# Narrower products at the causal diagonal, and one subtraction moved in the FFN

### What is the reference?

```python
q = _dequant_matmul(h, qw_q, scales_q)        # k, v alike; rope on q and k
scores = einsum('bhqd,bhkd->bhqk', q, k) / sqrt(HD)
attn = softmax(where(causal, scores, min))
ctx = einsum('bhqk,bhkd->bhqd', attn, v)
x = x + ga * _dequant_matmul(ctx, qw_o, scales_o)
h = layernorm(x) * (1 + cb) + sb
x = x + gb * ((silu(h @ W_gate.T) * (h @ W_up.T)) @ W_down.T)
```

### What does the change do?

Score chunks lose their least width of 256, so the first tile of each unit ends with a chunk of 128. In the values product the last key tile of each side takes only the right 128 columns, in front of the last product of the key tile before, which now closes the sum. For the first half of the tokens each side becomes one part instead of two. In the FFN, at the last slice of the first token half, VectorE's subtraction for the low part stands ahead of the cast of the next down weights.

```diff
             width = (first_tile(n) + 1) * P
             if width <= QB:
-                return [(0, max(width, NSMALL))]
-            return [(0, QB), (QB, max(width, QB + NSMALL))]
+                return [(0, width)]
+            return [(0, QB), (QB, width)]
...
             left, right = [(0, 0, half - 1), (0, half - 1, 2 * half - 2)], [(1, 0, half), (1, half, 2 * half)]
+            if half < TPB:
+                left, right = [(0, 0, 2)], [(1, 0, 4)]
...
                 c = slice(side * 2 * P, (side + 1) * 2 * P)
+                right = slice((2 * side + 1) * P, (side + 1) * 2 * P)
                 tiles = b * TPB + 2 * side + 2
-                for j in range(j0, j1):
+                for j in range(j0, min(j1, tiles - 1)):
                     at = j + TPB * (1 - b)
                     pe.matmul(CTX[:, c], v_hi[:, j, :], pT_hi[:, at, c], start=(j == 0), stop=False)
                     pe.matmul(CTX[:, c], v_hi[:, j, :], pT_lo[:, at, c], start=False, stop=False)
-                    mm = pe.matmul(CTX[:, c], v_lo[:, j, :], pT_hi[:, at, c], start=False, stop=(j == tiles - 1))
+                    if j == tiles - 2:
+                        pe.matmul(CTX[:, right], v_hi[:, j + 1, :], pT_hi[:, at + 1, right], start=False, stop=False)
+                        pe.matmul(CTX[:, right], v_hi[:, j + 1, :], pT_lo[:, at + 1, right], start=False, stop=False)
+                        pe.matmul(CTX[:, right], v_lo[:, j + 1, :], pT_hi[:, at + 1, right], start=False, stop=False)
+                    mm = pe.matmul(CTX[:, c], v_lo[:, j, :], pT_hi[:, at, c], start=False, stop=(j == tiles - 2))
...
+            def low_part(m):
+                s = m % 2
+                dve.wait_ge(hi_done, m + 1)
+                dve.tensor_tensor(mid_lo[s][:, :], mid[:, s, :], f32(mid_hi[s][:, :]), ALU.subtract).then_inc(lo_done, 1)
+
...
                     cast_gu(m + 2)
+                if m == MT - 1:
+                    low_part(m)
                 if m < LAST:
                     if m:
                         dve.wait_ge(down, m)
                     cast_down(m + 1)
-                dve.wait_ge(hi_done, m + 1)
-                dve.tensor_tensor(mid_lo[s][:, :], mid[:, s, :], f32(mid_hi[s][:, :]), ALU.subtract).then_inc(lo_done, 1)
+                if m != MT - 1:
+                    low_part(m)
```

More of the change, by code:

```diff
@@ L41 @@
 MT = M // P
-NSMALL = 256
 def f32(ap):
```

### Where does the old version spend its time?

One profiled execution on the slowest core, in us unless ns is written; L12 is line 12 of the kernel. 1 busy time (PEld: TensorE's weight loads), 2 busy tenths in 40 slices (PEclk: granted clock), 3 DMA queues, 4 the chain that ended last, 5 costly groups with the idle time before them and its releaser, 6 DMA issues. The chain is left out here.

```text
span 1240.7 us, 19705 instructions
## 1 busy us (share of the span) xinstructions
PE 1133.2 (91%) x6624; PEld 939.1 (76%) x6624; DVE 928.3 (75%) x1583; ACT 619.9 (50%) x1353; POOL 730.6 (59%) x561
## 2 busy tenths in 40 slices
PE   3679999999999999999999999999987888699997
PEld 3368888788778887888788878887875677588786
DVE  6768787887888788878887888788888767644434
ACT  2356556645655565556555655565554434324121
POOL 3679657866786588658855886587666433211100
PEclk9889999999999999999999999999998999899999
DMA  6222211311221123112221222122243120222222
GB/s 212 68 52 86 77 52 43 89 57 52 54 84 52 51 61 87 51 43 78 77 58 29 78 79 59 40 67 75 55 125 86 34 53 10 89 73 64 69 72 93
DMA packets 46269, 84.80 MB, mean 68 GB/s; under 512 B 7308, under 2 KB 7564, under 8 KB 46172
## 3 DMA queue, kind: packets, MB, share of 16 engines
q1 hardware_dynamic: 46172, 83.55, 23.5%
HBM read 60.33 MB, written 2.23 MB: 50 GB/s over the span
## 5 line engine op out<-in xcount | busy, mean ns | idle before, releaser
L783 ACT CAST pT_hi<-ps 128x512 fp32r<-128x512 f32 (+3 forms) x384 | 173.1, 483 | 254.9 <-PE ps L1293 191.6
L972 DVE TENSOR_TENSOR pT_lo<-ps,pT_hi 128x512 fp32r<-128x512 f32 (+3 forms) x384 | 210.3, 550 | 62.3 <-ACT pT_hi L783 60.4
L788 ACT ACTIVATE probs<-ps,neg_max 128x256 f32<-128x256 f32 (+7 forms) x256 | 192.7, 753 | 53.7 <-DVE neg_max L977 53.3
L925 DVE SCALAR_TENSOR_TENSOR acc<-ps,s_cols,acc 128x512 f32<-128x512 f32 x225 | 165.6, 746 | 62.9 <-PE ps L1367 62.7
L977 DVE TENSOR_REDUCE neg_max<-ps 128x1 f32<-128x256 f32 (+7 forms) x256 | 190.4, 744 | 20.6 <-PE ps L1284 20.6
L1332 PE MATMUL ps<-pT_hi,v_hi 128*128 128x256 f32 x640 | 194.0, 303 | 1.1 <-DVE acc L925 0.2
L1334 PE MATMUL ps<-pT_hi,v_lo 128*128 128x256 f32 x640 | 180.3, 282 | 0.0
L1333 PE MATMUL ps<-pT_lo,v_hi 128*128 128x256 f32 x640 | 179.9, 281 | 0.0
L1293 PE MATMUL ps<-ident,probs 128*128 128x128 f32 x1152 | 171.3, 274 | 4.0 <-DVE pT_lo L972 4.0
L648 POOL TENSOR_TENSOR ctx_lo<-ctx_full,ctx_hi 128x512 fp32r<-128x512 f32 x63 | 81.5, 1294 | 129.9 <-ACT ctx_hi L806 129.6
L942 DVE SCALAR_TENSOR_TENSOR q_raw<-ps,s_cols,q_raw 128x512 f32<-128x512 f32 x192 | 142.7, 743 | 19.7 <-PE ps L1257 18.7
(11 more groups left out here) (196 smaller groups left out, 2451.7 us busy)
## 6 DMA issues: line engine op xcount, KB each, us to landing
w_int<-in_wjobs SPq DMA_DIRECT2D x80, 256.0 KB, 2.6
gates<-q_raw SPq DMA_DIRECT2D x128, 128.0 KB, 2.3
z<-r_scratch SPq DMA_DIRECT2D x63, 256.0 KB, 3.4
raw<-in_ffn SPq DMA_DIRECT2D x28, 384.0 KB, 3.0
k_sined<-k_raw SPq DMA_DIRECT2D x32, 128.0 KB, 2.9
pT_hi_place<-in_x SPq DMA_DIRECT2D x3, 1024.0 KB, 10.2
out<-acc SPq DMA_DIRECT2D x8, 256.0 KB, 3.0
ctx_hi_place<-in_wmod SPq DMA_DIRECT2D x1, 1024.0 KB, 5.5
```

The source lines that it names most:

```text
L783: act.copy(turned_parts(n, j0, nj)[0], chunk_view(n, c, nj)).then_inc(turn_hi, 1)
L788: act.activation(probs_view(n), scores_view(n), ACT.Exp, bias=neg_max[:, n % 2:n % 2 + 1], scale=-1.0, accum_out=row_sum[:, unit % 2, t:t ...
L925: dve.scalar_tensor_tensor(out=out_sums(k), in0=bank, scalar=out_scale(k), in1=out_sums(k), op0=ALU.mult, op1=ALU.add).then_inc(block_summ ...
L972: dve.tensor_tensor(lo, chunk_view(n, c, nj), f32(hi), ALU.subtract).then_inc(turn_lo, 1)
```

### How long did it take before?

| | before |
|---|---|
| time, median of 3 runs | 1243.99 us (1242.82 to 1245.06) |
| profiled execution: its time, its span | 1242.6 us, 1240.7 us |
| busy over the span: TensorE, VectorE, ScalarE, GpSimd | 91%, 75%, 50%, 59% |
| TensorE busy from 300 to 500 us | 192.92 us |
| granted TensorE clock there | 1.00 |
| VectorE busy from 300 to 500 us | 161.58 us |
| TensorE's wait for the low part at the FFN's change of tokens | 1.12 us |

### Did it help?

Run time stayed within half a per cent, down by 0.28%.

The changed kernel takes 1240.81 us in the median against 1242.61 us for the kernel before, over 22 runs each. The ratio of the runs is put at 0.9972 (95% interval 0.9959 to 0.9985), about 3.5 us less, with an interval of about 2 to 5 us. The medians lie only 1.8 us apart and the means 2.8 us, so the times by themselves leave open how large the gain is.

A forecast was written before the change was run, and what follows sets the result against it. TensorE was taken to set the pace in attention, with weight loads setting the distance between narrow products. Sum: 1244 - 3 (values) - 5 (scores) + 3 (output block) - 0.3 (FFN) = about 1239 us, range 1230 to 1250.

The forecast's parts named there:

- TensorE sets the pace of the attention stage: Attention stage: TensorE is busy 193 of every 200 us with short waits, so the distance between product starts counts.
- A narrow product costs its weight load, not its columns: Attention's 576 narrowed products: in a row, weight loads set the distance, 0.11 us instead of 0.118.
- Values products: Attention, three narrowed products in each of 128 sides: 384 x 0.008 = 3 us saved.
- Scores: Attention, three narrowed products in each of 64 score tiles: 64 x 0.074 = 5 us saved.
- The moved output block: Attention, fourth head of first token half: longer wait, next block delayed about 0.4 us; 8 x 0.4 = 3 us lost.
- The FFN: FFN: one wait of 1.12 us shortens by about 0.3 us, once.
- The way to slower: Attention: narrow float32r products at a quarter rate per column, 63 us added, 1307 us; chance of slower overall 0.28.

### Why was the prediction right, and where its sizes were off?

The prediction forecast 5 us less, from four terms: two gains in attention, one loss there and a small gain in the FFN. Measured was a ratio of 0.9972 (0.9959 to 0.9985), about 3.5 us less. The main cause of the gain is the narrowing of the score chunks: with that edit alone the kernel before took 0.9968 of its time (0.9950 to 0.9986), about 4 us less. The main cause that the whole is not larger is that an output block was put ahead of six products that used to cover its wait: with that alone put back, the changed kernel took 0.9949 of the time of the kernel before (0.9932 to 0.9966) instead of 0.9972, and in the trace each group lost 0.31 us less.

- **TensorE sets the pace of the attention stage.** Right: with the clock full from 100 to 900 us it was busy 767 of 800 us (771 before), and got through 4819 products instead of 4798.
- **A narrow product costs its weight load, not its columns.** Right, and the reason why 576 products of half the width bring so little. Loads follow one another every 0.11 us; two products of 256 columns were 0.118 us apart. With 192 columns in the scores' narrow products instead of 128, the distance after the second stayed at 0.11 us. The product after a run of narrow ones shows it too: a values product of 256 columns behind three narrow ones is followed after 0.18 us (591.31 to 591.49) instead of 0.118, so the first narrow one's short distance of 0.06 us is paid back. The page "TensorE: Matmul & The Clock Gate" of the Trainium skill, section "LDWEIGHTS (loading the stationary operand)", has a load take its number of columns divided by 1.2, in ns; by that an estimate for 128 columns is 107 ns, and this trace agrees with 0.11 us.
- **Values products, a forecast gain of 384 x 0.008 = 3 us.** Right in kind, a little too large. A group became 0.76 us shorter with all narrow products and the old order, and 0.48 us shorter with the narrow scores alone; the difference, 0.28 us, is 2.2 us in 8 groups, or 0.017 us for each of a group's 16 sides instead of 0.024. No run had the narrow values products by themselves, but the changed kernel's trace gives the same size: four products took 0.455 us in the mean, 0.017 us less than four of 256 columns.
- **Scores, a forecast gain of 64 x 0.074 = 5 us.** Right at the spot: 0.36 us instead of 0.43 from the first narrow product to what follows the mask. What the sum left out is that two of a group's eight units keep nothing: with the narrow scores alone a group became 0.48 us shorter, so 3.8 us remain. Where they lose it is seen in TensorE's waits. In one unit of the fifth group an output block waited 0.67 us for VectorE before and waits 0.72 now, in another a query product waited 0.42 and waits 0.49. With the narrow scores alone the two waits are 0.71 and 0.49 us, so it is the scores' gain that goes there. The output block's row, first before, then after:

```profile
625.72 0.50 PE L1366 MATMUL ps<-ctx_hi,wo 128*128 128x512 f32 x1 [0.67 <-DVE q_raw L942]
```

```profile
624.07 0.50 PE L1372 MATMUL ps<-ctx_hi,wo 128*128 128x512 f32 x1 [0.72 <-DVE q_raw L943]
```

- **The moved output block, a forecast loss of 3 us.** Right, and a little too large: its wait became 0.80 us, six more such waits stand in the trace from 100 to 900 us, and the next output block starts 1.98 us after it instead of 1.58, the 0.4 us that the prediction gave. The kernel before with the parts merged alone lost 0.33 us in that one step of each group, and the changed kernel with the right side cut in two again won back 0.31 us a group, which is 2.5 us in 8.
- **The FFN, a forecast gain of 0.3 us once.** Half of it. The wait at the change of tokens fell from 1.12 to 0.95 us, and it is 0.95 us in every other trace with this edit, 1.12 in every one without. The subtraction reads what ScalarE's cast writes and now follows its end directly, so moving it further ahead would bring nothing more (timeline after):

```profile
1153.00 0.62 ACT L1628 CAST ffn_mid_hi<-ffn_mid 128x512 fp32r<-128x512 f32 x1 [0.76 <-DVE ffn_mid L1700]
1153.66 0.69 DVE L1692 TENSOR_TENSOR ffn_mid_lo<-ffn_mid,ffn_mid_hi 128x512 fp32r<-128x512 f32 x1
1154.40 0.50 PE L1761 MATMUL ffn_ps<-ffn_w_down,ffn_mid_hi 128*128 128x512 f32 x1 [0.95 <-DVE ffn_mid_lo L1692]
```

- **The way to slower, narrow float32r products at a quarter of the rate and 63 us more.** It did not occur: the first narrow product is followed after 0.06 us, and 64 more columns added 0.03 us to that.

With the measured sizes the sum is 3.8 + 2.2 - 2.5 + 0.2 = 3.7 us less, with about 3.5 measured. The three sizes in attention are differences of the same traces, so that they make up the 0.44 us of a group says nothing by itself; that the sum meets the measured ratio does. The terms that were mis-sized are the gains, 8 us forecast and 6.0 found; the loss was forecast 0.5 us too large, which made up for a part of that.

### What carries over to other kernels?

Before columns are taken off a product, look at its weight load: where every product brings its own weights, narrowing a product so far that its columns stream faster than the next weights load saves only down to the time of the load, here 0.01 us of the 0.06 that the columns promise. The one narrow product ahead of a short load keeps most of its gain. When parts of work are merged on an engine, look for what stood between them: six products had been covering a wait, and losing that cover cost 2.5 of the 6.2 us that the rest of the change had won.

### What did the runs show of the hardware?

A float32r product of 128 columns streamed at the rate of wider ones: the first of a run of narrow products was followed after 0.06 us with 128 columns and 0.09 us with 192, where 256 took 0.118. Between narrow products with float32r weights it was 0.11 us in a row, the distance of their loads. The bf16 weights of the mask have a shorter load (0.10 us of record against 0.19 for float32r), and the mask's record ends 0.07 us after that of the narrow product ahead of it (586.92 after 586.85 us), where the ends of the narrow float32r products before it lie 0.11 to 0.12 us apart. The section "Back-to-back issue gap" of the Trainium skill's page "TensorE: Matmul & The Clock Gate" has a sustained 81 ns for a load and a product of 128 columns; here, with float32r weights, it was 0.11 us, and the measurement decides for this type.
